# A decoder's cross-attention: the multiplication by the reciprocal denominators moved from VectorE to GpSimd

## What was changed

`normalise` is issued by GpSimd. For group i - 1 it stands in GpSimd's program after the two additions of key tile 3 of group i, and waits there for the three reciprocal pieces and for the copied context; the last group's stands after all additions. VectorE's stays out. Operands, tiles and semaphores are the same.

```diff
@@ gpsimd
+            def normalise(i):
+                pool.wait_ge(inverted, 3 * (i + 1))
+                pool.wait_ge(pv_taken, i + 1)
+                nc.gpsimd.tensor_tensor(context(i), context(i), rden[:], ALU.mult).then_inc(normalised, 1)
+
             for i in range(GROUPS):
...
                         nc.gpsimd.tensor_tensor(to, old, pair_tile(n), ALU.add).then_inc(summed, 1)
+                    if kt == 3 and i:
+                        normalise(i - 1)
                 if g == 1 and b:
                     spread(b - 1)
+            normalise(GROUPS - 1)
             spread(B - 1)
@@ vector
-            def normalise(i):
-                dve.wait_ge(inverted, 3 * (i + 1))
-                dve.wait_ge(pv_taken, i + 1)
-                nc.vector.tensor_tensor(context(i), context(i), rden[:], ALU.mult).then_inc(normalised, 1)
-
...
                     if i and s in (8, 11, 14):
                         invert(i - 1, (8, 11, 14).index(s))
-                    if i and s == 14:
-                        normalise(i - 1)
...
             for piece in range(3):
                 invert(GROUPS - 1, piece)
-            normalise(GROUPS - 1)
```

## The program it belongs to

```python
scores = jnp.einsum('bqghd,bkgd->bghqk', Q, K) + m * rel     # alibi
w = jax.nn.softmax(jnp.where(mask, scores, neg), axis=-1)
out = jnp.einsum('bghqk,bkgd->bqghd', w, V).reshape(b, q_len, G * Hpg * dh)
x = _layernorm(x + out @ Wo)
```

## Baseline

| what | value |
|---|---|
| time, median of 3 | 1464.57 us (1458.22 to 1469.81) |
| profiled execution, its span | 1455.63 us, 1453.8 us |
| busy PE / DVE / ACT / POOL, whole span | 1211.6 / 914.5 / 624.3 / 679.1 us |
| busy PE / DVE / ACT / POOL, 412 to 1057 us | 582.21 / 407.13 / 316.76 / 429.09 us |
| granted TensorE clock, 412 to 1057 us | 0.96 |
| granted TensorE clock, 722 to 740 us | 0.81 |
| granted TensorE clock, 640 to 680 us | 1.00 |
| L940, the 16 multiplications, shortest / median / longest | 691 / 3386 / 6043 ns |

### Its profile

The page is one execution under the profiler, slowest core; times in us unless marked ns, Lnnn a source line. Parts: engine busy times, 40 slices in busy tenths (PEclk is TensorE's granted clock), DMA queues, the critical chain, the costliest instruction groups (busy, mean ns, idle before and its releaser), DMA issues. The chain is left out here.

```text
span 1453.8 us, 15064 instructions
## 1 busy us (share of the span) xinstructions
PE 1211.6 (83%) x5378; PEld 605.7 (42%) x5410; DVE 914.5 (63%) x1086; ACT 624.3 (43%) x1050; POOL 679.1 (47%) x367
## 2 busy tenths in 40 slices
PE   5988888577889988998988998988547888888884
PEld 2434333234434443444434454433113455545553
DVE  0857596945666656667666676675136677767762
ACT  0243141410545544454544645446312565556544
POOL 1010011100667656865647756568602565556552
PEclk9999998878899999999999999999868999999997
DMA  8464253323111103002020110000031000000000
GB/s 319 156 259 145 81 172 130 115 70 100 58 40 35 41 21 91 23 22 56 16 77 23 35 44 22 12 23 1 1 125 53 8 8 16 15 15 8 16 15 23
DMA packets 43736, 90.53 MB, mean 62 GB/s; under 512 B 6328, under 2 KB 22588, under 8 KB 43088
## 3 DMA queue, kind: packets, MB, share of 16 engines
q1 hardware_dynamic: 33904, 53.88, 12.8%
q0 software_dynamic: 6048, 32.25, 6.1%
q10 hardware_dynamic: 3712, 3.48, 0.7%
HBM read 59.15 MB, written 12.47 MB: 49 GB/s over the span
## 5 line engine op out<-in xcount | busy, mean ns | idle before, releaser
L754 ACT ACTIVATE c_probs<-c_ps_s 128x512 f32<-128x512 f32 x512 | 294.9, 599 | 278.9 <-PE c_ps_s L860 267.3
L928 DVE TENSOR_REDUCE c_mx<-c_ps_mx 128x1 f32<-128x1024 f32 x256 | 306.2, 1215 | 167.0 <-PE c_ps_mx L849 165.4
L706 POOL TENSOR_TENSOR c_acc<-c_acc,c_probs 128x1024 f32<-128x1024 f32 x160 | 377.8, 2394 | 58.4 <-ACT c_probs L754 57.8
L860 PE MATMUL c_ps_s<-c_q,c_k 128*128 128x512 f32 x512 | 274.7, 561 | 23.8 <-ACT c_probs L754 16.4
L849 PE MATMUL c_ps_mx<-c_k,c_q 101*128 101x512 f32 x512 | 175.2, 425 | 43.8 <-DVE c_mx L928 34.4
L278 PE MATMUL a_ps_qkv<-a_w_qkv,a_xT 128*128 128x512 f32 x384 | 176.7, 621 | 16.3 <-DMA a_xT<-in_xT_t 8.3
L860 PEld LDWEIGHTS c_ps_s<-c_q,c_k 128*128 128x128 f32 x512 | 96.3, 194 | 195.4 <-ACT c_probs L754 132.4
L706 POOL TENSOR_TENSOR c_acc<-c_probs 128x1024 f32<-128x1024 f32 x32 | 75.4, 2379 | 208.6 <-PE c_ps_job L827 150.1
L873 PE MATMUL c_ps_pv<-c_probs,c_v 128*32 128x512 f32 x1024 | 138.0, 611 | 1.8 <-ACT c_probs L754 1.8
L849 PEld LDWEIGHTS c_ps_mx<-c_k,c_q 101*128 101x128 f32 x512 | 100.8, 202 | 86.1 <-DVE c_mx L928 45.5
L278 PEld LDWEIGHTS a_ps_qkv<-a_w_qkv,a_xT 128*128 128x128 f32 x384 | 76.5, 201 | 112.6 <-issue 94.6
(11 more groups left out here) (155 smaller groups left out, 1768.9 us busy)
## 6 DMA issues: line engine op xcount, KB each, us to landing
a_w_raw<-in_w_ffn POOLq DMA_DIRECT2D x32, 768.0 KB, 6.3
ctxT<-in_ctxT SPq DMA_DIRECT2D x4, 2048.0 KB, 9.6
c_q<-c_q_hi SPq DMA_DIRECT2D x128, 64.0 KB
w_quantized<-a_w_ints POOLq DMA_DIRECT2D x18, 384.0 KB, 2.8
c_k<-c_k_hi SPq DMA_DIRECT2D x32, 128.0 KB
c_q<-c_q_lo SPq DMA_DIRECT2D x64, 64.0 KB
out<-f_res SPq DMA_DIRECT2D x16, 256.0 KB, 2.0
a_w_qkv<-in_w_qkv SPq DMA_DIRECT2D x3, 1024.0 KB, 11.6
```

Source lines behind the costliest of these rows:

```text
L706: nc.gpsimd.tensor_tensor(to, old, pair_tile(n), ALU.add).then_inc(summed, 1)
L754: nc.scalar.activation(exp_tile(n), ps_s[n % 2][:], ACT.Exp).then_inc(exp_done, 1)
L860: nc.tensor.matmul(ps_s[n % 2][:], k[:, g, kt * P:(kt + 1) * P], q[:, g, j, :], start=True, stop=True).then_inc(s_done, 1)
L928: nc.vector.tensor_reduce(out=mx[:, i % 2, m:m + 1], in_=ps_mx[m % 2][:], axis=AX.X, op=ALU.max).then_inc(mx_taken, 1)
```

## Forecast, written ahead of the run

TensorE was taken to set the pace in the cross-attention, busy 582 of 645 us. Stalls -33, clock -8 and last group +2 gave -39 us, less a few us: 1428 us, range 1416 to 1444.

## On the chip

New time over old: 0.9684, so faster.

| what | before | after |
|---|---|---|
| time, median | 1467.19 us (4 runs, 1458.22 to 1473.82) | 1418.95 us (4 runs, 1414.78 to 1419.31) |
| ratio after / before | | 0.9684, 95% interval 0.9641 to 0.9728 |
| profiled execution, its span | 1455.63, 1453.8 us | 1418.76, 1417.0 us |
| busy PE / DVE / ACT / POOL, whole span | 1211.6 / 914.5 / 624.3 / 679.1 us | 1207.2 / 858.4 / 624.1 / 695.3 us |
| first to last context copy (L758, now L766) | 412.39 to 1036.05 us | 413.03 to 998.40 us |

What follows compares the result with a forecast made beforehand.

Steps and rivals of the forecast that it cites:

- it gets no turn while GpSimd adds: Cross-attention: VectorE's multiplication, both operands in SBUF, seems shut out during GpSimd's back-to-back additions, taking 6.03 instead of 0.69 us.
- The removed stalls: Cross-attention: TensorE's 10 waits for the reductions, 32.9 us, come nearly all from VectorE's multiplication and go; -33 us.
- The clock after a stall: Cross-attention: after long waits TensorE's granted clock falls to 0.81, costing one or two us each; 8 us in all.
- GpSimd's room: Cross-attention: GpSimd, waiting 150 us for "den" jobs, can absorb 16 multiplications of about 1.2 us except in the last group.
- the tail: Last group: the extra multiplication delays additions by 1.2 us, and the last multiplication is 0.5 us longer; +2 us.
- The sum: Whole kernel: -33 - 8 + 2 = -39 us, less a few us, giving 1428 us.
- an allowance for waits that other jobs would fill: Whole kernel: a few us taken off the 39 us gain, because other jobs would fill some waits.
- The danger named in the prediction: GpSimd's additions set the pace, costing some 2 us in each of 15 groups; about 1482 us; slower by over 1%: 0.04.

## Looking back

### Why the kernel became faster, and where the prediction was right

**The cause.** On VectorE the multiplication of two 128x512 tiles in SBUF was held up while GpSimd added tiles in SBUF back to back: 0.69 us when GpSimd was idle, 5.4 to 6.0 us in 8 of 16 groups. My sentence that it gets no turn while GpSimd adds is too strong: in the other seven groups it came in behind the first addition that it met, and took 0.80 to 1.35 us. After a long one the reductions behind it came late, the two PSUM buffers that they empty stayed full, and TensorE, which sets the pace, stood still 3.0 to 5.4 us each time. Three runs show it from three sides. With a maximum over one of the two tiles in the multiplication's place, one operand instead of two, the kernel took 1414.98 us and TensorE's waits for the reductions 0.9 us; with GpSimd's additions halved and VectorE's program untouched, 1404.03 us and 4.1 us; with the change in place and a useless two-operand multiplication put back on VectorE, 1487.89 us and 57.9 us. The kernel with the change took 1418.95 us, with 0.2 us of such waits, and the one before 1467.19 us, with 32.9 us. That the multiplication came before the reductions, or took VectorE's time, is not the cause: the one-operand instruction stands at the same place for the same 0.69 us and costs no stall. Nor is it the 128x512 output: a VectorE instruction with one operand in SBUF that writes as much took 0.69 us in the middle of GpSimd's additions.

The Trainium skill states the conflict: on the page "SBUF — State Buffer", section "Who interferes with whom", a VectorE instruction with two SBUF inputs contends with a GpSimd instruction that reads SBUF, and `tensor_reduce` on trn2 never contends. The traces agree: 691 to 6043 ns for the two-operand instruction, 686 to 687 ns for the 16 reductions put in its place.

**The removed stalls: right.** I put nearly all of TensorE's 32.9 us of waits for reductions down to the multiplication. Eight of the ten waits, 31.5 us, follow a long one; the other two, 1.4 us, follow one of 1.35 us. After the change a single wait of 0.2 us is left.

**The clock after a stall: right in kind, a little small.** I gave 8 us for matmuls that run slowly after each stall. The windows of the stage, of the kernel before and then of the kernel after: stretch and length in us, busy us (records) of PE, PEld, DVE, ACT and POOL, the granted clock, DMA share, GB/s:

```profile
412.00:1036.00 624.00, 573.15 (x2637) 267.58 (x2635) 403.06 (x351) 315.59 (x571) 422.22 (x190) 0.97 0.12 32
```

```profile
413.00:998.00 585.00, 563.13 (x2635) 259.20 (x2634) 347.67 (x336) 315.13 (x571) 437.77 (x205) 0.99 0.13 34
```

The same matmuls, but for two records, took 10.0 us less. Stalls and clock make 41.5 us; the groups with a long multiplication give 42.5 us.

**GpSimd's room: right but for the tail, which was mis-sized.** I allowed 2 us, for one multiplication in the last group and a slower one at the very end. Against the run with the one-operand maximum in its place, which has no multiplication anywhere and took 1414.98 us, the change costs 4.0 us. The 13 intervals up to the 14th context copy take 521.5 us with the multiplications on GpSimd and 522.3 us with none. The last interval takes 32.00 us against 27.57 us: without maxima to make, TensorE runs through it quickly and GpSimd's additions set the pace. Three steps, each read against the 15th context copy, make up the 4.4 us. The additions of the last group but one end 1.2 us later, by the multiplication among them; the ring of exponentials fills, and ScalarE waits for GpSimd (10.9 us over the stage, 6.1 us with no multiplication). The "den" job behind them then finds TensorE at a granted clock of 0.54 (970 to 976 us; 1.00 from 971 to 977 us with no multiplication), after a wait of 1.25 us for exponentials, and each of its two parts takes 1.94 instead of 1.06 us. So the last group's additions, which wait for that job, start 3.2 us later, and with the multiplication among them they end 4.4 us later. I had counted the last of these steps alone. The first part of that job, in the kernel after and with no multiplication:

```profile
970.56 1.94 PE L831 MATMUL c_ps_job<-c_acc,c_ones 128*32 128x512 f32 x8 [0.55 <-POOL c_acc L711]
```

```profile
970.51 1.06 PE L824 MATMUL c_ps_job<-c_acc,c_ones 128*32 128x512 f32 x8
```

The end of the kernel after, TensorE's timeline:

```profile
1004.50 1.94 PE L831 MATMUL c_ps_job<-c_acc,c_ones 128*32 128x512 f32 x8 [6.16 <-POOL c_acc L711]
1013.68 6.73 PE L843 MATMUL c_ps_job<-c_wo,c_cT 128*128 128x512 f32 x8 [5.54 <-POOL c_cT L693]
```

TensorE waits 6.16 us for the last additions (7.03 before) and 5.54 us for the last multiplication's result (4.94 before). The danger named in the prediction, additions that set the pace in 15 groups, came true at the end alone.

**The sum: right for the profiled pair, in part by luck, and short for the medians.** I took 39 us off, and 37 after an allowance for waits that other jobs would fill; the two profiled executions differ by 36.8 us. Such waits do not show in the eight groups, which won 42.5 us, a little more than the 41.5 us of stalls and clock; the allowance happened to cover what the tail cost beyond my 2 us, 4.5 us in all. The medians differ by 48.2 us. What was missing is that the profiled execution of the kernel before, 1455.63 us, was faster than all 27 of its other executions on record. In a second profiled execution of that kernel, 1467.32 us, the waits for reductions were 38.9 us instead of 32.9 us, and its first 13 groups took 8.7 us longer. I sized the stalls from one favourable draw. The change took the spread away too: 1414.78 to 1419.31 us, against 1458.22 to 1473.82 us.

### What to carry to other kernels

When one instruction on VectorE has a median several times its shortest time, look at what GpSimd does at that moment: if the instruction ends just after GpSimd's run (0.55 us here), it waited for GpSimd. Moving the two-operand work to GpSimd, between its own instructions, paid here because GpSimd had slack: the work queues there instead of being shut out; an instruction with one SBUF operand may stay. Size such a wait from more than one profiled execution, since between two executions of the same kernel three of the 16 multiplications changed from short to long or back.

### What the runs showed that was not expected

**VectorE is passed over between two GpSimd instructions, though not always.** The Trainium skill, on the page "SBUF — State Buffer" named above, section "Summary: rules for kernel authors", says that the second to issue blocks until the first finishes. By that, as an estimate from the rows, the wait would be one addition at most, 2.4 us. The kernel before shows more. Single additions around the long multiplication that ran from 722.91 to 728.94 us, each line from a window of its own, and below them a short multiplication with the two additions around it:

```profile
721.37 2.42 POOL L706 TENSOR_TENSOR c_acc<-c_acc,c_probs 128x1024 f32<-128x1024 f32 x1
723.71 2.39 POOL L706 TENSOR_TENSOR c_acc<-c_acc,c_probs 128x1024 f32<-128x1024 f32 x1
726.02 2.37 POOL L706 TENSOR_TENSOR c_acc<-c_acc,c_probs 128x1024 f32<-128x1024 f32 x1
```

```profile
426.01 2.37 POOL L706 TENSOR_TENSOR c_acc<-c_acc,c_probs 128x1024 f32<-128x1024 f32 x1
...
427.61 1.33 DVE L940 TENSOR_TENSOR c_cT<-c_cT,c_rden 128x512 f32<-128x512 f32 x1
...
428.33 2.82 POOL L706 TENSOR_TENSOR c_acc<-c_acc,c_probs 128x1024 f32<-128x1024 f32 x1
```

The long one sat through the rest of one addition and two whole ones, and ended 0.55 us after the last. The short one ended 0.56 us after the addition that it met, and the next addition took 2.82 us instead of 2.37 us: here it was GpSimd that was held up. All seven short ones that met additions are of this kind; the addition behind them takes 2.81 to 2.86 us. Where the measurement and the page differ, the measurement decides: the wait can outlast the instruction that VectorE met, as the 9.46 us of a useless multiplication put back on VectorE show, which sat through the rest of one GpSimd instruction and four whole ones. What decides who goes next is not shown. No gap shows between the additions in either case, and the moment alone does not decide: the ninth group's multiplication started 2.13 us into an addition in both executions of the kernel before, and took 5.42 us in one and 0.80 us in the other.

**A stall of the same length costs different amounts behind it.** In the third interval both traces of the kernel before show a wait of 3.02 us. In one the two matmuls behind it took 0.74 us, with a mean granted clock of 0.72 over the 6 us from the wait's end; in the other 1.22 us, and 0.50, half of full speed, over as long, and the interval was 46.15 instead of 44.84 us. TensorE had stood still equally long, so the wait alone does not say what the clock will cost.
